# Spreading the W_o products of a recurrence step over fewer levels

**Trace summary.** How to read it: one execution, slowest core, us unless ns; L and a number is a source line. 1 busy time by engine, 2 the same in 40 slices (tenths; PEclk the granted TensorE clock), 3 DMA queues, 4 the chain that set the end, 5 groups by cost and what they waited for, 6 DMA issues and landing times. The chain is left out here.

```text
span 3227.6 us, 61454 instructions
## 1 busy us (share of the span) xinstructions
PE 3011.4 (93%) x22368; PEld 2350.4 (73%) x22368; DVE 1892.7 (59%) x2578; ACT 1240.5 (38%) x2109; POOL 966.1 (30%) x685
## 2 busy tenths in 40 slices
PE   5886899999999999989999769999999999889999
PEld 2231688888888888868888657777777778678887
DVE  6994654564445655565455267777777777433332
ACT  4775222232222322222222166666666666322221
POOL 1100434433333344433333122332323323022121
PEclk9997899999999999999999879999999999999999
DMA  7554634363335433353332333444444444322221
GB/s 221 187 192 158 191 120 125 123 180 121 123 122 155 147 117 123 125 152 123 122 122 84 108 119 112 131 129 133 123 135 121 138 132 127 122 95 84 85 91 65
DMA packets 332951, 418.17 MB, mean 130 GB/s; under 512 B 33761, under 2 KB 199137, under 8 KB 332737
## 3 DMA queue, kind: packets, MB, share of 16 engines
q1 hardware_dynamic: 332736, 415.04, 40.8%
HBM read 270.77 MB, written 142.61 MB: 128 GB/s over the span
## 5 line engine op out<-in xcount | busy, mean ns | idle before, releaser
L733 POOL TENSOR_TENSOR p_xx<-p_h 128x512 f32<-128x512 f32 x256 | 393.9, 1539 | 944.8 <-DVE p_prod L797 854.4
L918 PE MATMUL p_out<-p_hi,p_whi 128*128 128x512 f32 x1536 | 602.3, 392 | 15.2 <-DVE p_lo L789 12.2
L918 PE MATMUL p_out<-p_lo,p_whi 128*128 128x512 f32 x1536 | 603.0, 393 | 0.0
L918 PE MATMUL p_out<-p_hi,p_wlo 128*128 128x512 f32 x1536 | 602.0, 392 | 0.0
L797 DVE SCALAR_TENSOR_TENSOR p_prod<-p_mix,p_maa,p_xx 128x512 f32<-128x512 f32 x256 | 192.0, 750 | 633.9 <-issue 473.1
L868 ACT ACTIVATE p_stage<-p_out 128x512 f32<-128x512 f32 x256 | 153.2, 598 | 817.7 <-PE p_out L918 817.7
L1361 ACT COPY r_rbd<-r_rb 64x512 f32<-64x512 f32 x448 | 282.6, 631 | 318.5 <-DVE r_rb L1220 300.1
L1173 POOL TENSOR_TENSOR r_kb<-r_kb,r_decays 128x512 f32<-128x512 f32 x192 | 228.9, 1192 | 565.0 <-PE r_a L1530 471.3
L789 DVE TENSOR_TENSOR p_lo<-p_xf,p_hi 128x512 fp32r<-128x512 f32 x256 | 367.0, 1442 | 0.1
L918 PEld LDWEIGHTS p_out<-p_hi,p_whi 128*128 128x128 f32 x1536 | 290.1, 189 | 79.8 <-DVE p_lo L789 13.3
L918 PEld LDWEIGHTS p_out<-p_hi,p_wlo 128*128 128x128 f32 x1536 | 290.1, 189 | 64.0
(11 more groups left out here) (135 smaller groups left out, 4976.0 us busy)
## 6 DMA issues: line engine op xcount, KB each, us to landing
p_h<-hT SPq DMA_DIRECT2D x256, 256.5 KB, 2.9
p_factor<-in_factors SPq DMA_DIRECT2D x128, 256.0 KB, 2.9
n_x<-in_hidden SPq DMA_DIRECT2D x32, 512.0 KB, 6.4
hT<-n_h SPq DMA_DIRECT2D x64, 256.0 KB, 2.5
wT<-n_stage SPq DMA_DIRECT2D x64, 256.0 KB, 2.0
kT<-p_stage SPq DMA_DIRECT2D x64, 256.0 KB, 2.1
rT<-p_stage SPq DMA_DIRECT2D x64, 256.0 KB, 2.1
gT<-p_stage SPq DMA_DIRECT2D x64, 256.0 KB, 2.1
```

The costliest lines, as they stand in the source:

```text
L733: pool.tensor_tensor(xx[:, b % 2, :], h[:, b, 0:WIN], h[:, b, 1:WIN + 1], ALU.subtract).then_inc(xx_ready.sem, 1)
L918: mm = pe.matmul(ps_out[n % 4][:], left, right, start=b == 0 and xs is hi and ws is w_hi, stop=b == CB - 1 and xs is lo)
```

**Old kernel.**

| | before |
|---|---|
| median of 3 runs | 3231.55 us (3226.67 to 3237.58) |
| profiled execution | 3229.41 us |
| its span | 3227.6 us |
| TensorE matmul busy | 3011.4 us (93%) |
| VectorE busy | 1892.7 us (59%) |
| ScalarE busy | 1240.5 us (38%) |
| GpSimd busy | 966.1 us (30%) |
| from 1950 to 2740 us, inside the recurrence: TensorE | 765.04 of 790 us |
| the same: VectorE | 603.89 of 790 us |
| the same: ScalarE | 512.62 of 790 us |
| the same: GpSimd | 239.81 of 790 us |

**Task.**

```python
x = L0_attn_hidden
x = x + _L0_attn_ref(_layernorm(x), ...)
x = x + _L0_ffn_ref(_layernorm(x), factors, bias)   # einsum('btd,rde->bte') / sqrt(8) + bias

# the last part of _L0_attn_ref
def step(S, inputs):
    r_t, k_t, v_t, w_t = inputs
    kv = k_t[..., :, None] * v_t[..., None, :]
    out_t = jnp.einsum('bhn,bhnm->bhm', r_t, u[None, :, :, None] * kv + S)
    S = kv + w_t[..., :, None] * S
    return (S, out_t)
_, outs = jax.lax.scan(step, S0, (rh, kh, vh, wh))
out = outs.transpose(1, 0, 2, 3)
mean = out.mean(-1, keepdims=True)
var = out.var(-1, keepdims=True)
out = (out - mean) * jax.lax.rsqrt(var + EPS)
out = out.reshape(Bq, Tq, Cq) * ln_gamma + ln_beta
out = out * g
return jnp.einsum('bta,ca->btc', out, W_o)
```

**Modification.** The 24 products of the second half are split 5, 2, 2, 8 and 7 behind levels 0, 1, 2, 3 and 4 before. After, they are split 12 and 12 behind levels 3 and 4. The first half keeps 12 and 12 behind levels 5 and 6. The products, their order among themselves, their operands and every wait stay the same; `project` waits ahead of product 0, which now comes behind level 3.

```diff
-            SECOND = {0: range(5), 1: range(5, 7), 2: range(7, 9), 3: range(9, 17), 4: range(17, 24)}
+            SECOND = {3: range(12), 4: range(12, 24)}
             FIRST = {5: range(12), 6: range(12, 24)}
```

**After the run.** Slower: a run takes 0.98% more time than it did.

The changed kernel takes 3263.15 us (3260.54 to 3265.39) against 3229.11 us for the kernel before on the same chip: a ratio of 1.0098, 95% interval 1.008 to 1.0116. It is slower, by about 1%.

The account below looks back on a forecast made before the run. TensorE was taken to bound each recurrence step. Saving 0.6 us in 12 steps behind the loop's edge gave 7 us, with little won elsewhere: 3226 us, range 3212 to 3250, no change within 0.3% likeliest (0.46).

Parts of the forecast that it names:

- TensorE bounds the step, and fewer groups of products save time: In the recurrence TensorE's matmuls follow one another; removing three groups behind levels 0 to 2 saves about 0.6 us per step.
- Level 1 stalls by about 0.4 us, level 2 by 0.2 us: Level 1 waits about 0.4 us for scaled keys and placed receptances, level 2 0.2 us more for turned bonus sums.
- Level 3 should just meet its operands: At level 3, wanted up to 2.65 us earlier, operands should be ready just in time; no stall was counted.
- Behind the loop's edge the 0.6 us are kept: In 12 steps behind the loop's edge, TensorE's 1.70 us stop lets other engines get ahead, so the 0.6 us remain.
- The other steps of the loop: gain and stalls cancel: In steps not behind the loop's edge, gain and stalls are near 0.6 us each, so little is won.
- The side named as slower: 1.2 us of stalls in every step, 3250 us: VectorE scaling, ScalarE placing, level, three times without products between, slips to 1.2 us stalls; 32 x 0.6 us lost; slower: 0.24.

**Why the prediction was wrong.**

It said 3226 us (3212 to 3250), most likely no change; measured were 3263.15 us, 0.98% slower.

A step works one chunk of the recurrence in levels 0 to 6 on TensorE. Each level needs keys that GpSimd scales, and receptances that VectorE scales and ScalarE then places. The W_o products that the change moved are filler between the levels.

**The main cause.** With no products behind levels 0 to 2, TensorE ends level 2 so early that GpSimd starts to scale the keys (2120.38 us) just ahead of VectorE's scaling of the receptances (2120.53 us). VectorE's instruction then takes 1.63 us instead of 0.67, ScalarE places later by as much, and TensorE is idle for 1.09 us ahead of level 3. With one added wait that keeps GpSimd behind VectorE at this level, and nothing else changed, a step fell from 29.53 to 28.85 us; before the change it was 28.71. So keeping the two instructions apart gives back 0.7 of the 0.8 us that a step lost, and the time came to 3244.47 us, against 3233.32 for the kernel before on that chip (a ratio of 1.0033, where the change had 1.0098). With five products put back behind level 0 and none behind levels 1 and 2, VectorE starts first and takes 0.68 us, and the kernel took 3220.22 us on the same chip, a ratio of 0.9955: faster than before the change.

**Step by step:**

- *TensorE bounds the step, and fewer groups of products save time.* Right in sum, and uneven in its parts. The prediction put the saving at 0.6 us a step, 0.2 us for each of three groups. Two products between levels 1 and 2 cost 0.75 us (4.13 before, 3.38 without them, in the kernel with five products behind level 0), of which two products at 0.23 us, their spacing in the timelines, explain 0.46. The five between levels 0 and 1 cost 1.16 us (3.84 before, in a step not behind the loop's edge, 2.68 without them): just the products. With five products behind level 0 and none behind levels 1 and 2, a step is 0.44 us shorter than before.
- *Level 1 stalls by about 0.4 us, level 2 by 0.2 us.* Right in size. Level 0 to level 1 takes 3.09 us in a step after (2112.53 to 2115.62), where 2.68 are needed: 1.66 us for the level and the bonus sums (2112.53 to 2114.19) and 1.02 us for the transposes (2145.51 to 2146.53 behind the loop's edge, where nothing waited); level 1 to level 2 takes 3.52 where 3.36 are needed, which is what it takes with the products back behind level 0.
- *Level 3 should just meet its operands.* This step failed: a wait that the forecast put at nothing, without a number, is the largest of the step. Level 2 to level 3 takes 4.35 us in the same step, where 3.05 suffice when nothing waits (2112.54 to 2115.59 with five products behind level 0): 1.3 us late. About 0.95 us is the lengthening of VectorE's scaling, which in the trace before took 0.67 us with GpSimd idle beside it. The forecast asked when each operand would be ready, and not which instructions would now run at the same time. The rest, some 0.35 us, was in the rows before: there the receptances of level 3 were placed at 2111.85 (2110.60 + 1.25), and by the forecast's own terms (2.65 us fewer of products ahead, 0.6 us of stalls) level 3 would come at 2113.53 - 2.65 + 0.6 = 2111.48. After the change VectorE waits 0.39 us for the turned bonus sums (ready at 2119.08), and then needs 1.2 us for its copy before it can scale. With GpSimd's instruction cut to an eighth of its columns, level 3 still came 0.4 us late.
- *Behind the loop's edge the 0.6 us are kept.* Wrong for the same reason. That step has no stall at levels 1 and 2, but its level 3 is as late: the instruction took 1.63 us there too, and TensorE was idle for 1.12 us. Such a step went from 29.74 to 30.17 us. With GpSimd kept behind VectorE it took 29.34, 0.4 us less than before the change, so most of the saving was there to be kept. In the trace the loop has 11 such steps, and not 12: its first pass is entered without the stop.
- *The other steps of the loop: gain and stalls cancel.* They lost most: 28.15 us before, 29.36 after. The stalls are 0.4, 0.2 and 1.3 us at levels 1, 2 and 3, 1.9 us in all, worked out from starts as above, and the saving is 0.7: 2.7 us less for the three groups, 2.0 more for the two that grew.
- *The side named as slower: 1.2 us of stalls in every step, 3250 us.* The direction was right, and level 3 does wait for the chain of VectorE and ScalarE. But that chain alone, with GpSimd kept out of its way, left a step only 0.14 us longer than before; it was GpSimd's instruction beside it that made it long. The range ended at 3250 since no term of it was for two engines getting in each other's way.

**The sum.** From level 0 of the first step to the last W_o product the trace after is 25.4 us longer. The 5th to the 31st step took 797.2 us against 775.3, 21.9 us more. The 32nd, up to its last level, took 0.3 us more, and the first four, which have no second half of a projection, 0.6 us less. The work behind the last level took 3.9 us more. This last part is not the meeting of the two engines: where no level is left, TensorE stops 1.51 us ahead of the outputs and 2.34 us ahead of the transposes of the normed output. It is back at 56.9 us, from 60.8, with five products behind level 0, and stays at 60.8 with the added wait. The forecast had no term for it.

The granted clock explains little. Two steps of the loop after ran partly at the lower of its two levels (0.66 of full speed from 2620 to 2630 us, 0.83 from 2680 to 2690) and took 32.2 and 30.7 us, where 30.0 is the median of their kind. One did before (0.86 from 2300 to 2310 us: 31.3 against 29.7). That is 1.3 us of the 21.9. In the work behind the last level it was 0.83 from 2810 to 2820 us after, which may be the 1 us of the 3.9 that the longer stops (2.9 us) leave: the next 24 products took 6.8 us without the stop behind them, where 5.7 is usual.

The interval of the ratio gives 26 to 38 us for the whole. The remaining 7.5 us between the two profiled executions arose ahead of the recurrence, where the code is the same, and this start varied by 5.7 us among the four other kernels profiled, which share that code; the change was not shown to cause them.

**The mechanism.** The rows show that VectorE's multiplication is held while GpSimd's instruction runs: 1.63 us beside 1.24 us of GpSimd, 0.78 beside 0.39, 0.67 with none, and GpSimd is the one held (1.51 instead of 1.15 us) where VectorE started 0.2 us ahead. The Trainium skill says in "SBUF — State Buffer", section "SBUF: two separate sides", that VectorE and GpSimd share a pair of ports as "an **exclusive lock**, not a bandwidth split", held for the whole instruction by whichever starts first, and that VectorE takes it for operations with two SBUF inputs, against a GpSimd operation that reads SBUF. The traces agree: the operation held is a multiplication of two SBUF tensors and ends 0.54 us behind GpSimd's end, while a predicated copy whose data come from PSUM took 0.72 us beside GpSimd (2111.01, before) and 0.70 without it (2122.09, after). The held one does not pay quite the whole of its own time behind the other's end: 0.55 of 0.67 us here, and 1.08 of 1.20 us in a subtraction of two SBUF tensors, with the added wait.

**What to carry to other kernels.**

Filler work on TensorE also spaces out the other engines. When it moves, list for each stretch which VectorE and GpSimd instructions will now start together, and price a VectorE operation on two SBUF tensors as GpSimd's remaining time plus its own, less 0.12 us by the rows here (1.09 + 0.67 - 0.12 gives 1.64, measured 1.63). Here GpSimd's start 0.15 us ahead turned 0.67 us into 1.63.

Not every group of filler is needed. Five products behind level 0 were enough to free levels 1 and 2 of theirs, and fewer, longer groups then saved 0.44 us a step. Look too at the steps that have fewer levels or none: the moved products had covered waits there, and TensorE stopped 2.9 us longer without them.

When two such instructions have to be close, an added wait that puts the critical one first is cheap: here it moved the delay to a subtraction that no level waits for, and gave back 0.7 us a step. It was not free, as level 3 then waited 0.37 us for GpSimd's keys.

**What was not expected of the hardware.**

The swing from one order to the other is larger than either overlap: in the kernel with five products behind level 0 the two scalings start 0.19 us apart with VectorE first, after the change 0.15 us apart with GpSimd first, and VectorE's instruction is 0.68 us in one and 1.63 us in the other. A margin of a few tenths of a microsecond decides about 1 us a step.

At a hundredth of a microsecond the recorded starts no longer tell who goes first. In four steps of the changed kernel outside the loop, two ahead of it and two behind, GpSimd's row starts about 0.01 us ahead of VectorE's, and yet VectorE took its usual time and GpSimd was held (DVE and POOL in one of them):

```profile
1975.91 0.68 DVE L1220 TENSOR_TENSOR r_rb<-r_rb,r_decays 128x512 f32<-128x512 f32 x1
...
1975.90 1.70 POOL L1173 TENSOR_TENSOR r_kb<-r_kb,r_decays 128x512 f32<-128x512 f32 x1 [2.14 <-PE r_a L1530]
```
